# Routing the first expert layer in two halves, the first half ahead of the end of attention

## The edit

The first layer's routing is done in two phases. Phase one takes the first 8 row tiles alone: VectorE picks their experts within attention tiles 14 and 15 (0-based), and, after the last softmax, places the counting sums, the slots, the one-hots and the experts of the first FIRST = 9 expert tiles; these are full tiles of 128. Its map is inverted with 16 products instead of 32. Phase two picks for the other 8 row tiles and gives the leftover rows and the other 30 expert tiles; its parts stand in the steps of the first six expert tiles, on VectorE, TensorE and ScalarE. The last turns of attention (tiles 13 to 15) and the last logits move behind phase one or into the first expert step. GpSimd fetches w1 for four expert tiles before the first rows, and stores the shares itself, once per phase. The order of the expert tiles is otherwise the same; rows of a tile, biases (now all 64 columns, turned once at the start and chosen by expert number) and buffers' places differ. The first 12 steps are unrolled instead of 4. The core of the diff:

```diff
+HALF_T = NT // 2
+GA = NG // 2
+FIRST = -(-(HALF_T * P * TOPK - NE * (P - 1)) // P)
+HEAD = 12
...
+        W1S = [W[:, at * W0E:(at + 1) * W0E].rearrange("p (k n) -> p k n", k=KC) for at in (2, 3, 0, 1)]
...
-            for t in range(NT):
+            for t in range(NT - 1):
...
                 if i >= WB:
                     pool.wait_ge(e["h_ready"], 2 * (i - WB) + 2)
-                pool.indirect_dma_start(W1S[:, i % WB].rearrange("p k n -> p (k n)"), None,
+                elif i >= 2:
+
+                    pool.wait_ge(a["s_ready"], 32 * (i - 1))
+                pool.indirect_dma_start(W1S[i % WB].rearrange("p k n -> p (k n)"), None,
                                         w1.rearrange("e (r k) n -> (e r) (k n)", k=KC),
                                         bass.IndirectOffsetOnAxis(ap=w1row[:, i:i + 1], axis=0)
                                         ).then_inc(e[f"w1_here_{i % WB}"], 16)
...
+            def keep_shares(half):
+
+                pool.wait_ge(r["shares_set"], half + 1)
+                t = slice(0, NT if half else HALF_T)
+                pool.dma_start(shares[2 * half].rearrange("(p c t) o -> p c (t o)", p=P, c=TOPK)[:, :, t],
+                               wgt[:, 0:TOPK, t]).then_inc(e["shares_stored"], 16)
+
             if L == 0:
                 pool.wait_ge(r["w1_rows"], 1)
-                fetch_w1(0)
-            pool.wait_ge(r["rows_known"], 3)
-            all_rows(pool, L)
+                for i in range(WB):
+                    fetch_w1(i)
+                pool.wait_ge(e["shares_stored"], 16)
+                keep_shares(0)
+                pool.wait_ge(r["rows_known"], 3)
+                for u in range(3):
+                    pool.wait_ge(U[f"rows_stored_{u}"], 16 * len(range(u, HALF_T, 3)))
+                fetch_rows(0)
+                fetch_rows(1)
+            rstd(NPAIR + NT, (NT - 1) % 4, 1, bias=True)
+            if L:
+                pool.wait_ge(r["rows_known"], 3)
+                all_rows(pool, L)
             if L:
                 for j in range(NS):
                     fetch_routed(j)
...
                     store_part(j)
                 return
             for i in range(NS):
-                fetch_rows(i)
-                if i:
+                if i == FIRST - 2:
+                    keep_shares(1)
+                if i == FIRST:
+                    pool.wait_ge(r["rows_known"], 6)
+                    all_rows(pool, 0)
+                if i >= 2:
+                    fetch_rows(i)
+                if i >= WB:
+                    if i == FIRST:
+                        pool.wait_ge(r["w1_rows"], 2)
                     fetch_w1(i)
                 if i == 0:
-                    pool.wait_ge(e["shares_stored"], 16)
+                    pool.wait_ge(e["shares_stored"], 32)
+                if i == FIRST:
+                    pool.wait_ge(e["shares_stored"], 48)
                 fetch_share(i)
...
+                if L == 0 and i == NT:
+                    act.wait_ge(r["exp_in"], 1)
+                    nc.scalar.activation(wgt[:, 0, 0:HALF_T], wgt[:, 0, 0:HALF_T], ACT.Exp
+                                         ).then_inc(r["exp_out"], 1)
...
                     last.then_inc(e["h_act"], 1)
+                    if isinstance(i, int) and i == 0:
+                        if s == 0:
+                            keep_turned(NT + 3)
+                        else:
+                            keep_logits_t(NBATCH - 1)
                 if not (isinstance(i, int) and i == n - 1):
                     keep_xt(i + 1, 1 - u)
-
+                if isinstance(i, int) and i == 0:
+                    keep_logits(NBATCH - 1)
+                if isinstance(i, int) and i == 2:
+                    weigh()
+
+            keep_turned(NT + 1)
+            normalise(NT - 2)
+            keep_turned(NT + 2)
+            nc.scalar.activation(mark[:, 2:3], onec[:], ACT.Gelu)
             keep_xt(0, 0)
+            normalise(NT - 1)
             over_quads(act, step_gelu)
...
+                if L == 0 and i >= NT - 2:
+                    for stage in ([0], [1], [2, 3, 4])[i - NT + 2]:
+                        route_first(stage)
...
+            def places_of(lo, g0, g1):
+
+                return nc.vector.tensor_tensor(lo[:, g0:g1], R_q[:, None, :].to_broadcast([P, g1 - g0, P]),
+                                               place[:, g0:g1, None].to_broadcast([P, g1 - g0, P]), ALU.is_equal)
...
+            def first_phase(stage):
+
+                if stage == 0:
+                    pick(0, 0, HALF_T, 2, 1)
+                elif stage == 1:
+                    pick(1, 0, HALF_T, 2, 2)
+                    compare(0)
+                elif stage == 2:
+                    sum_first()
+                elif stage == 3:
+                    find_first()
+                elif stage == 4:
+                    know_experts(FULL[:, 1:NE], 0, FIRST)
+                    tiles_of(HI_A, HT_A, GA, 0, FIRST)
+                    places_of(LO_A, 0, 8)
+                    places_of(LO_A, 8, GA).then_inc(r["places_set"], 1)
+                    set_shares(0)
+                else:
+                    know_rows(dve, 0, own, FIRST, 0, 2)
...
+            def second_phase(i):
+
+                if i == 0:
+                    pick(0, NT - 4, NT, 4, 5)
+                    pick(1, NT - 4, NT, 4, 6)
+                    compare(1)
+                elif i == 2:
+                    sum_all()
+                elif i == 3:
+                    find_rest()
+                    tiles_of(HI_B, HT_B, NG, FIRST, NSB)
+                elif i == 4:
+                    for part in range(4):
+                        last = places_of(LO_B, 8 * part, 8 * part + 8)
+                    last.then_inc(r["places_set"], 1)
+                    know_experts(ends9[:, 1:NE], FIRST, NSB)
+                elif i == 5:
+                    set_shares(1)
+                    know_rows(dve, 0, own, NSB, FIRST, 4)
+
+            def between():
+
+                pick(0, HALF_T, NT - 4, 3, 3)
+                pick(1, HALF_T, NT - 4, 3, 4)
+
+            return first_phase, between, second_phase
...
+                if fixed and i < 6:
+                    second_phase(i)
+
+            dve.wait_ge(U["ctx_copied"], 2)
             choose_bias(0, 0, later=False)
+            add_attended(NT - 1)
+            between()
...
+            def count_first():
+
+                pe.wait_ge(r["onehot"], TOPK)
+                pe.wait_ge(a["p_copied"], 3 * (NT - 1) + 2)
+                n = GA * NE
+                nc.tensor.matmul(PS[:, 4, 0:n], R_ub, Z_M[:, 0:GA].rearrange("p g e -> p (g e)"), start=True,
+                                 stop=True)
+                nc.tensor.matmul(PS[:, 4, n:2 * n], onesb[:], Z_M[:, 0:GA].rearrange("p g e -> p e g"), start=True,
+                                 stop=True).then_inc(r["totals"], 1)
...
+        def invert_phase(pe, phase):
+
+
+            r = R[0]
+            lo, ht, n = (LO_B, HT_B, NG) if phase else (LO_A, HT_A, GA)
+            pe.wait_ge(r["places_set"], phase + 1)
+            for g in range(n):
+                last = nc.tensor.matmul(PS[:, 4, 0:2 * ht.shape[3]], lo[:, g], ht[:, g].rearrange("p w j -> p (w j)"),
+                                        start=g == 0, stop=g == n - 1)
+            last.then_inc(r["totals"], 1)
...
+                if fixed and i == 2:
+                    count_up()
+                if fixed and i == 5:
+                    invert_phase(pe, 1)
                 for s in range(2):
                     up_turned(i, u, s, q, later)
+                    if fixed and i == 0:
+                        if s == 0:
+                            turn_row(NT - 1)
+                        else:
+                            route(NBATCH - 1)
                 if not (fixed and i == n - 1):
                     turn(*((h, 1) if u == 0 else (h + 1, 0)))
+                if fixed and i == 0:
+                    route_back(NBATCH - 1)
                 if not (fixed and i == 0):
                     down(i - 1, 1 - u, expert(1 - u))
+                if fixed and i == FIRST - 1:
+                    pe.wait_ge(R[0]["w1_rows"], 2)
                 if not (fixed and i == n - 1):
                     look_up(i + 1, 1 - u)
 
-            invert(pe, 0)
-            pe.wait_ge(R[0]["w1_rows"], 2)
-            pe.wait_ge(U["bias_loaded"], 16)
-            for c in range(FC0):
-                last = nc.tensor.matmul(PS[:, 4, c * NS:(c + 1) * NS], b1f[:, c * P:(c + 1) * P], selc[0:NE],
-                                        start=True, stop=True)
-            last.then_inc(R[0]["biases_chosen"], 1)
+            pe.wait_ge(A[0]["p_copied"], 3 * NT)
+            invert_phase(pe, 0)
+            turn_o(NT - 1)
+            turn_row(NT - 3)
+            project(NT - 1)
+            turn_row(NT - 2)
             pe.wait_ge(U["w0_loaded"], 16 * NE)
             turn(0, 0)
-            pe.wait_ge(R[0]["rows_known"], 3)
+            pe.wait_ge(R[0]["w1_rows"], 1)
```

(101 more changed lines are left out.)

170 lines of the change are left out of this document (134 added, 36 removed).

## What the kernel has to compute

```python
def _L0_ffn_ref(x, gate_w, w1, b1, w2, b2):      # x: 2 x 1024 x 256
    TOP_K = 2; B, S, D, F, E = (2, 512, 256, 1024, 8)
    ...
    gate_scores = jax.nn.softmax(xf @ gate_w, axis=-1)
    topk_scores, topk_idx = jax.lax.top_k(gate_scores, TOP_K)
    topk_scores = topk_scores / jnp.sum(topk_scores, axis=-1, keepdims=True)
    h = jax.nn.gelu(jnp.einsum('td,edf->etf', xf, w1) + b1[:, None, :], approximate=False)
    y = jnp.einsum('etf,efd->etd', h, w2) + b2[:, None, :]
    y_sel = y[topk_idx.T, tok[None, :]]
    out = jnp.einsum('kt,ktd->td', topk_scores.T, y_sel)
...
x = x + jnp.tanh(g_xattn[0]) * _L0_xattn_ref(_layernorm(x), ctx_1024, ...)
x = x + jnp.tanh(g_ffn[0]) * _L0_ffn_ref(_layernorm(x), ...)
```

## Where the time went without the edit

| | us |
|---|---|
| kernel before, median of 3 runs | 879.18 |
| the profiled execution | 874.65 |
| its span | 872.6 |
| PE busy | 800.6 (92%) |
| DVE busy | 353.4 (41%) |
| ACT busy | 332.6 (38%) |
| POOL busy | 389.9 (45%) |
| expert products of the first layer (lines 1543 and 1552), share of the chain | 16% and 15% |

### One profiled run, no edit

One profiled execution on the slowest core, in us unless ns is written; L12 is line 12 of the kernel. 1 busy time (PEld: TensorE's weight loads), 2 busy tenths in 40 slices (PEclk: granted clock), 3 DMA queues, 4 the chain that ended last, 5 costly groups with the idle time before them and its releaser, 6 DMA issues.

```text
span 872.6 us, 16241 instructions
## 1 busy us (share of the span) xinstructions
PE 800.6 (92%) x5499; PEld 688.8 (79%) x5500; DVE 353.4 (41%) x1006; ACT 332.6 (38%) x879; POOL 389.9 (45%) x476
## 2 busy tenths in 40 slices
PE   5789997379999999999996789999998999999997
PEld 5679996269999999999995778999775777777774
DVE  5558885801111111111111678887565222222236
ACT  2346764033333333333332225666542332233231
POOL 4501111067777777777752200111102667666610
PEclk9989999579999999999998889999999999999999
DMA  7900202077777777777753930100100122221228
GB/s 236 309 1 26 74 20 78 9 258 198 197 198 198 198 201 195 199 198 200 195 141 91 382 95 8 44 27 26 44 19 20 55 62 63 65 61 61 79 81 258
DMA packets 60145, 106.27 MB, mean 122 GB/s; under 512 B 9356, under 2 KB 49839, under 8 KB 55095
## 3 DMA queue, kind: packets, MB, share of 16 engines
q0 software_dynamic: 21216, 66.51, 28.1%
q1 hardware_dynamic: 38151, 38.81, 13.6%
q10 hardware_dynamic: 720, 0.17, 0.1%
HBM read 86.82 MB, written 18.64 MB: 121 GB/s over the span
## 4 chain that ended last, share of the span: by engine, by line
PE 86%; DVE 6%; DMA 4%; issue 2%; ACT 1%; POOL 0%; SPq 0%; DVEq 0%; POOLq 0%; ACTq 0%
PE PS L1543 16%; PE PS L1552 15%; PE PS L1615 14%; PE PS L1400 8%; PE PS L1634 8%; PE PS L1384 5%; PE PS L1420 4%; PE PS L1360 3%; PE PS L1310 3%; PE PS L1287 2%; PE PS L1625 2%; PE PS L1606 1%; PE PS L1532 1%; DMA arena<-parts 1%; DMA X<-in_x_dram 1%
## 5 line engine op out<-in xcount | busy, mean ns | idle before, releaser
L734 ACT ACTIVATE arena<-PS,arena 128x128 f32<-128x128 f32 x312 | 89.2, 368 | 177.0 <-PE PS L1543 176.9
L1543 PEld LDWEIGHTS PS<-arena,W 128*128 128x128 f32 x1248 | 147.9, 195 | 4.2 <-ACT arena L722 2.3
L1543 PE MATMUL PS<-arena,W 128*128 128x128 f32 x1248 | 148.4, 278 | 1.7 <-ACT arena L722 1.7
L1615 PE MATMUL PS<-W 128*128 (+1 forms) x440 | 148.7, 460 | 0.9 <-ACT W L748 0.9
L1552 PE MATMUL PS<-W,arena 128*128 x624 | 141.2, 379 | 0.7 <-DVE arena L1146 0.7
L1552 PEld LDWEIGHTS PS<-W,arena 128*128 128x128 f32 x624 | 116.0, 191 | 15.2 <-issue 1.1
L414 POOL TENSOR_SCALAR small<-small 128x1 f32<-128x1 f32 (+1 forms) x48 | 10.6, 220 | 235.1 <-DVE small L967 191.9
L1146 DVE TENSOR_TENSOR arena<-PS,AW 128x256 f32<-128x256 f32 x39 | 16.6, 425 | 240.5 <-PE PS L1552 236.9
L1615 PEld LDWEIGHTS PS<-W 128*128 128x128 f32 x440 | 78.9, 190 | 28.3 <-ACT W L748 1.4
L440 POOL DMA_INDIRECT share<-shares,row_of x78 | 73.8, 946 | 23.8 <-issue 23.8
L1634 PE MATMUL PS<-W 128*128 (+1 forms) x330 | 82.0, 385 | 0.7 <-ACT W L757 0.6
(11 more groups left out here) (212 smaller groups left out, 1119.4 us busy)
## 6 DMA issues: line engine op xcount, KB each, us to landing
W<-in_L_ffn_w_dram SPq DMA_DIRECT2D x8, 1024.0 KB, 12.0
rows<-XN SPq DMA_DIRECT2D x32, 128.0 KB, 1.7
arena<-parts SPq DMA_DIRECT2D x16, 256.0 KB, 4.2
W<-in_L_ffn_w_gate_dram SPq DMA_DIRECT2D x8, 352.0 KB, 7.9
W<-in_L_ffn_w_up_dram SPq DMA_DIRECT2D x8, 352.0 KB, 8.2
X<-in_x_dram SPq DMA_DIRECT2D x4, 512.0 KB, 9.5
sums<-X SPq DMA_DIRECT2D x2, 1024.0 KB, 4.4
X<-sums SPq DMA_DIRECT2D x4, 512.0 KB, 5.3
```

Source lines behind the costliest of these rows:

```text
L734: last = nc.scalar.activation(FB["HT"][:, u, 4 * s + c], PS[:, 2 * u + s, c * P:(c + 1) * P], ACT.Gelu, bias=BC[:, u, 4 * s + c:4 * s + c ...
L1543: last = nc.tensor.matmul(PS[:, 2 * u + s, c * P:(c + 1) * P], W1S[:, q, k, (4 * s + c) * P:(4 * s + c + 1) * P], FB["XT"][:, u, k], start ...
L1615: last = nc.tensor.matmul(PS[:, 2 * u + s, 0:F1], FS["XT"][:, u, k], W1a[:, bass.ds(ex * WG1 + (s * KC + k) * F1, F1)], start=k == 0, stop ...
```

## Measured

The kernel now needs 0.7% more time.

The changed kernel took 885.4 us (median of 5 runs, 883.84 to 885.95) against 879.18 us (878.64 to 881.31): a ratio of 1.007, 95% interval 1.0038 to 1.0102. It is slower by some 6 us, well under one per cent. Its profiled execution took 885.41 us, with a span of 883.5 us.

The account below looks back on a forecast made before the run. TensorE was taken to bound the expert layer at 7.3 us a step, behind 36.4 us of routing. Start -2, moved work +5.5, one-hots wait +5.5 and late gather +3 gave +12, so 891 us, range 881 to 899.

Parts of the forecast that it names:

- The start: Ahead of the expert layer: first turn of gathered rows near 178 us, 2 us earlier than before; term -2.
- four weight fetches of 1.05 MB: GpSimd's queue ahead of the first rows: keeps order, 4.1 us per w1 fetch at 258 GB/s, 16 for four.
- GpSimd's statistics of tile 14: Before the first w1 fetch: GpSimd must finish them, near 157 us, since VectorE does its part behind sums, slots and one-hots.
- The turns, logits, count and inversion: Moved from the routing gap into the expert steps, on TensorE's path: about 5.5 us added.
- TensorE's stand for the place one-hots: Step 5 begins with the inversion, one-hots start only after step 4's down product: TensorE stands about 5.5 us.
- The late gather of tile 7: GpSimd's second store of shares waits for VectorE ahead of it: tile 7's row and weight fetches late by about 3 us.
- The forecast direction: Whole kernel: slower, given 0.78; within 0.3% 0.09, faster 0.13.
- The rival in the forecast: Row gather not held up by w1 fetches, first turn near 166, late store hidden: about 876 us; faster given 0.13.

## Review

### Why the time came out at 885 us, and what the prediction had of it

The main cause: routing in two phases brings the first expert products 7.1 us nearer, but puts the second phase's inversion (TensorE's products that turn the map of slots into rows) and a wait of GpSimd into the expert steps, where TensorE had next to no idle time. From the first up product (the product of a tile's rows with w1) to that of tile 8 it took 72.7 us instead of 58.9. With the second inversion moved behind the down product and the second store of shares moved to just ahead of its first reader, the same stretch took 59.5 us and the kernel 871.75 us, 0.9933 of the kernel before (0.9903 to 0.9964).

The forecast was 891 us, with 881 to 899 as the range, from a sum of +12 us; measured were +6.2 by the medians and +6.8 by the stretches of the two traces. Times of the first turn (TensorE's transposition of the first gathered rows) are counted from the scores of attention tile 15, since the two profiled executions differ by 4.8 us ahead of them. Point by point:

- The start was forecast 2 us earlier, because four weight fetches of 1.05 MB would hold up the first rows by 16 us at 258 GB/s. This is the step that was mis-sized: it was 7.1 us earlier. The mechanism was right: rows queued behind weights come late. With the rows ahead of three of the four fetches, the first turn came 9 us earlier still (30.9 instead of 40.0 us), although the three fetches followed at once and the DMA engines' share was 0.95 from 164 to 168 us. The rate was wrong: from the issue of the first fetch to the first turn it took 16.3 us, where the forecast had 21 (157 to 178). The page's 258 GB/s was that of a stretch with fewer fetches queued, in which the DMA engines were busy for 0.76 of the time, so it was a demand and not a limit; with four queued they moved more. The windows view, first of that slice of the kernel before, then of the changed kernel:

```profile
174.50:196.30 21.80, 15.66 (x93) 14.55 (x93) 1.37 (x6) 6.79 (x20) 14.98 (x16) 0.73 0.76 258
```

```profile
164.00:168.00 4.00, 0.75 (x3) 0.29 (x2) 3.24 (x14) 1.87 (x3) 3.39 (x4) 0.50 0.97 381
168.00:172.00 4.00, 0.00 (x0) 0.00 (x0) 0.73 (x4) 0.00 (x0) 2.08 (x5) 0.50 1.01 414
```

  The last two columns are the DMA engines' share and GB/s: 381 and 414 GB/s at a full share, with a store of 1 MB beside the fetches. The Trainium skill, "DMA: Bandwidth & Descriptors", section "Two DMAs through the same engine are not ordered", says that descriptors within one queue of one DMA engine start in order but are pipelined, so that an earlier one may not have finished writing when a later one completes. The traces fit the order of starting, with a row gather issued at 167.06 us whose rows were turned at 177.35 us behind four weight fetches, against 163.22 and 168.07 us behind one, in the kernel with the rows put ahead of three fetches.
- GpSimd's statistics of tile 14 were said to hold back the first fetch. They did: with that tile's work on VectorE put first, the first fetch waited for the experts alone and the first turn came 3.9 us earlier (36.1 instead of 40.0 us). No gain in the timed median is shown for that.
- The turns, logits, count and inversion that move into the expert steps were priced at 5.5 us. Net, they cost about 1.9. The first four steps took 29.9 us with the turns, logits and count in them, against 29.8 before. That 0.1 is a balance: before, the first up product took 6.39 us with more of it at the low clock (3.63 + 1.95 in two halves after), and TensorE stood 1.27 us ahead of the second, which it no longer did; by these figures the moved work itself took about 2.2 us, an estimate. The inversion took 1.76 us, not 2.8 (four groups of 0.70 us, as before). Both ran at the granted clock 0.50, but the products of before had 78 columns and the new ones have 60; by the width alone it would be 2.2 us, an estimate, and the rest isn't explained. It took 1.08 us, at the granted clock 1.00, where it didn't come behind a wait.
- TensorE's stand for the place one-hots was forecast at 5.5 us and took 5.54. With the inversion moved it was gone, and the steps were 7.6 us shorter, since 1.6 us of slow clock behind it went too (next up product 5.37 us against 3.73; the granted clock of that step was 0.82), and 0.7 us in the inversion. That slow clock was missing from the sum. The Trainium skill, "TensorE: Matmul & The Clock Gate", section "What's actually happening", states the two levels of 1.2 and 2.4 GHz and that TensorE falls to the lower when idle; the trace agrees: 5.54 us of idle time, then the inversion at a granted clock of 0.50 and the step at 0.82 behind it.
- The late gather of tile 7 was forecast at 3 us and took 4.8 (the up products of tiles 6 and 7 were 12.0 us apart, where 7.26 is the rule). With the second store of shares put ahead of tile 9 they were 7.26 apart. Where the store stood, GpSimd waited 20.4 us for the shares, which VectorE sets only behind its use of a down product that TensorE itself had late.

In terms: -7.1 + 1.9 + 5.5 + 1.6 + 4.8 = +6.7 us (6.8 unrounded). The forecast direction rested on the two waits, and these came as said. The size owes something to luck: the start and the moved work were forecast 5.1 and 3.6 us too dear, the slow clock and the late gather 1.6 and 1.8 us too cheap, so that 3.4 us of one kind covered a part of 8.7 us of the other. The rival in the forecast, a gather that isn't held up and a hidden store, giving 876 us, needed two things that the change has not; a kernel in which both were made true, along with the inversion moved, took 859.52 us against 873.95 of the kernel before.

What stays open: with the store moved alone the median fell by 7.6 us where the stretches account for 4.7 (5.1 in the steps, less 0.4 in the first turn). With the statistics moved alone it fell by 2.5 us, but the kernel before took 5.2 us less in that series too (873.95 against 879.18 us), so no gain is shown. The changed kernel was timed in one series only.

### What to carry to other kernels

When work leaves a gap and moves into a stretch in which TensorE is never idle, ask for each piece not how long it takes but whether its input is ready when the in-order engine comes to it; here the busy time moved was cheap, and moving two waits of in-order engines out of the way shortened the expert steps by 13.2 us. Put a store, or a wait, just ahead of its first reader in a queue that also feeds somebody else, and put the small gather that starts a pipeline ahead of the bulk prefetches. A rate read from a stretch is a limit only if the DMA share there is full.

### What the runs showed of the hardware

- The DMA engines moved 381 to 414 GB/s with four gathers of 1 MB queued from GpSimd and a store of 1 MB beside them, at a share of 0.97 to 1.01; the highest rate in any slice of the page before is 382 GB/s. In the slice of 258 GB/s the share was 0.76.
- The same stretch of attention (58 to 66 us), with TensorE busy for 7.75 us or more of 8, ran at the granted clock 1.00 in two of the eight profiled executions, at 0.50 to 0.53 in five and at 0.63 in one, one execution of each kernel. The scores of tile 15 came at 131.36 and 132.54 us in the two, and at 135.45 to 137.65 us in the six. The executions of the kernel before span 12 us (871.53 to 883.76), with the quick ones at the higher mean clocks (871.53 us at 0.965, 883.76 us at 0.950). What decides it was not looked into.
- A wait of TensorE of 5.54 us cost more behind it by the clock: the inversion took 1.76 us at a granted clock of 0.50 instead of 1.08 at 1.00, and the up product 5.37 us instead of 3.73 (0.82 over its step).
- A gather of 128 rows issued behind four gathers of 1 MB was used 10.3 us after its issue, behind one of them 4.9 us.
